# A four-layer graph kernel on eight cores: a new order of the first layers' work, and dummy products in the slicing stretch

## The chip, the cores and the metric

The kernel runs on the eight cores of one Trainium2 chip, each with its own share of the graphs and with no traffic between cores. The time is that of the slowest core, in device microseconds (us), as a median over runs. Each core has TensorE (PE), VectorE (DVE), ScalarE (ACT), GpSimd (POOL) and SyncE (SP, which here only issues DMAs); each engine works through its own list of instructions in order and waits on semaphores.

## The reference, cut to what matters

The input is x, 128 graphs of 64 nodes with 128 features, and a 0/1 matrix adj for each graph. Four layers follow, each added to x:

1. graph attention on layernorm(x): Wh = h W, scores from two vectors, masked by adj, softmax, product with Wh, ELU;
2. a mixture of experts on layernorm(x): one shared and eight private experts (128 to 512, Gelu, 512 to 128), each token weighted by the two best of eight routing probabilities;
3. a second graph attention, with leaky scores and a Gelu at its end;
4. a slicing layer on layernorm(x): softmax weights sw that spread each node over 64 slices for each of 8 heads, the slice tokens st, a two-way state-space scan with a gate over the 64 slice tokens ("hydra"), and back to nodes through sw and a last product.

```python
sw = softmax((xm @ W_slice.T + b_slice) / temp)          # xm = x @ W_x.T + b_x
st = einsum('bhnc,bhng->bhgc', fx, sw) / (sw.sum(2) + 1e-5)
```

The kernel multiplies W_x and W_slice once ("slicing weights"), so that the logits of sw come from x in one product.

## The kernel before, in words

**Tiles.** A core has 16 graphs, that is 1024 tokens in 8 tiles of 128, worked in two groups of 4 tiles. In the order strings below a step of the second group has a prime (A3'). Products that need more than bf16 are split: each operand is a bf16 "hi" and a bf16 "lo" rest, and three products (hi hi, hi lo, lo hi) are summed. Weights come in as float32 and are split on the chip.

**Two blocks.** The first block does layers 1 and 2 (function `first_layers`, with layer 3 of group 0 woven in), the second does the rest of layer 3 and the slicing layer (`slices_phase`). All engines meet between the blocks.

**Order.** There is no planner: each engine's order is written out by hand, as a string of step names for each engine in `FIRST_ORDER` and `LAST_ORDER`; `in_order` calls the functions of these names one after the other. A step with the same name on two engines is two halves of one thing, linked by semaphores.

**The front**, until the first expert starts, is one chain for group 0: A0 statistics (VectorE), A1 the rstd (GpSimd), A2 normalise, A3 transposes (TensorE) and their copy (ScalarE), A4 scores, A5 mask and row maximum (VectorE), E6 exponentials (ScalarE) with A6 the product Wh (TensorE) and its copy beside them, A7 transposes of the probabilities and their copy, A8 their product with Wh, A9 scale and the minimum with 0 for the ELU (line 807, into `ez`), A10 its exponential (ScalarE), A11 the ELU and the sum, B11 statistics, A12 moments and rstd, A13 normalise, A14 transposes, A15 routing logits and the split into `h2hi` (line 829, a cast) and `h2lo` (line 831), A16 the shift and the exponential of the routing. Then comes H-0.

**Experts.** H-e is the first product of expert e (12 matmuls of 512 columns, three for each of four banks) and on ScalarE two Gelus for each bank (lines 651 and 652: one gives `g_hi`, one stays in the bank); L-e on VectorE takes `g_lo` from the two; Y-e is the second product, T-e on VectorE adds it to X. H-e+1 needs the banks that L-e has read. Before H-e, W-e loads the expert's weights (SP), casts them to `w_hi` (VectorE, line 885) and subtracts for `w_lo` (GpSimd, line 429). SP loads expert e when `w_lo` of expert e-2 is done. On GpSimd, W-1 also waits until group 0 is normalised (A13), W-2 until both groups are.

**Weights of the last layer** are prepared beside this. P0-0: GpSimd centres W_x (line 486), TensorE multiplies (lines 634 and 636, float32). P1-1 to P1-3 (VectorE) divide and split the result. P5-k and P6-k split four slices of two weight matrices: a load (SP), one or two casts (ScalarE, P5 at line 726), a subtraction (GpSimd). P3-k and P7 split a bias row in three parts. K0 to K3 on SP are the first loads; A6 waits for five of them (semaphore `products`), one in K0 and four in K1.

**Dummies.** Hot-n issues n products of zeros with 512 bf16 columns into a bank that nobody reads; Warm-k issues some behind a semaphore (0: line 804, 1: line 813, 2: the moments of A12).

**The slicing stretch** in the second block: for each tile t, Fa-t (TensorE, two products in three parts, then row maximum and difference on VectorE), Fe-t (exponential on ScalarE, sum and scaling on VectorE and GpSimd, line 1435), Fb-t (32 float32 products), Fc-t and Ft-t (transposes), with C3' to C12' of layer 3 between them. DT, X, Z and S steps behind it are the hydra part.

```python
def Warm(_g, k):
    pe.wait_ge((s.z, s.x1, s.veps2)[k], 1)
    for _ in range((4, 5, 4)[k]):
        pe.matmul(psH[FFC - 1][:], m.zeros[:, 0:P], m.zeros[:], start=True, stop=True)
```

Of the kernel before, what the change touches and what calls it, by code (L numbers as in the profile page):

```python
# [71 lines left out]
def after(eng, sem, count):  # L72

    if count > 0:
# [1753 lines left out]
```

## Time and profile before

| what | value |
|---|---|
| time, median of 3 runs | 321.15 us (320.08 to 321.86) |
| the profiled execution: its time | 323.44 us |
| its span on the slowest core (first to last instruction) | 321.7 us |
| spans of the eight cores | 315.2 to 321.7 us |
| busy on the slowest core: TensorE | 292.2 us, 91% |
| VectorE | 241.3 us, 75% |
| ScalarE | 204.3 us, 64% |
| GpSimd | 100.0 us, 31% |

The busy shares are means over stages: in the expert stretch, a third of the span, ScalarE is busy nearly all the time, in the slicing stretch VectorE is. The matmul clock that a core was granted is given as a share of 2.4 GHz: 1.00 is 2.4 GHz, 0.50 is 1.2 GHz. Profiled instructions are printed with their start, their duration, the engine, the line, and in brackets the idle time ahead of them and what ended it.

### The profile page before, as it was taken

Reading aid. Unit: us, or ns where it says so; the run is one execution under the profiler, and the core shown is the slowest. Engines: PE = TensorE matmul, PEld = TensorE weight load, DVE = VectorE, ACT = ScalarE, POOL = GpSimd, SP = SyncE. Lnnn points to the kernel's source line nnn. Section 1 sums busy time; section 2 is a strip of 40 time slices with the busy share of each in tenths; the row PEclk is TensorE's granted clock in tenths of the full one; section 3 lists DMA queues with packets and bytes.
Section 4 is the critical chain, followed back from the end, with each engine's and each line's share of the span. In section 5 each row is a group of like instructions: output and inputs, shape, how many; then the busy total and the mean of one; then the engine's idle time right before and its main releaser. Section 6 shows DMA issues by size and latency. Waiting matters only on the chain.

```text
span 321.7 us, 7453 instructions; the slowest of 8 cores (315.2 to 321.7 us)
## 1 busy us (share of the span) xinstructions
PE 292.2 (91%) x2895; PEld 190.2 (59%) x2895; DVE 241.3 (75%) x624; ACT 204.3 (64%) x367; POOL 100.0 (31%) x113
## 2 busy tenths in 40 slices
...
DMA packets 8618, 12.00 MB, mean 37 GB/s; under 512 B 3771, under 2 KB 5317, under 8 KB 8582
## 3 DMA queue, kind: packets, MB, share of 16 engines
...
q8 instruction: 23, 0.38, 0.5%
q14 instruction: 13, 0.11, 0.1%
...
## 4 chain that ended last, share of the span: by engine, by line
PE 32%; DVE 12%; issue 4%; POOL 2%; ACT 1%; SPq 1%; DMA 1%; ACTq 0%; POOLq 0%; DVEq 0%
PE bank L1070 6%; PE bank L1072 6%; PE bank L1071 6%; PE bank L1251 2%; PE bank L1294 2%; PE bank L1308 2%; POOL swbd L1435 1%; PE bank L1231 1%; PE bank L1268 1%; PE bank L1200 1%; DVE cv L1565 1%; DVE U L1502 1%; DVE rowmax_d L1468 1%; SPq L1658 1%; PE bank L1135 1%
## 5 line engine op out<-in xcount | busy, mean ns | idle before, releaser
L651 ACT ACTIVATE g_hi<-bank,b 128x512 bf16<-128x512 f32 x72 | 52.0, 722 | 1.8 <-PE bank L531 1.5
L752 DVE TENSOR_TENSOR g_lo<-bank,g_hi 128x512 bf16<-128x512 f32 x72 | 46.2, 682 | 8.0 <-ACT bank L652 7.8
L652 ACT ACTIVATE bank<-bank,b 128x512 f32<-128x512 f32 x72 | 50.4, 700 | 0.0
L542 PE MATMUL bank<-w_hi,g_hi 128*128 128x128 bf16 x288 | 49.2, 219 | 0.5 <-DVE g_lo L752 0.5
L544 PE MATMUL bank<-w_hi,g_lo 128*128 128x128 bf16 x288 | 49.2, 219 | 0.0
L543 PE MATMUL bank<-w_lo,g_hi 128*128 128x128 bf16 x288 | 49.2, 219 | 0.0
L542 PEld LDWEIGHTS bank<-w_hi,g_hi 128*128 128x128 bf16 x288 | 28.2, 98 | 2.2 <-DVE g_lo L752 0.7
L543 PEld LDWEIGHTS bank<-w_lo,g_hi 128*128 128x128 bf16 x288 | 28.2, 98 | 1.5
L529 PE MATMUL bank<-h2hi,w_hi 128*128 128x512 bf16 x72 | 27.4, 380 | 1.7 <-DVE g_lo L752 1.4
L544 PEld LDWEIGHTS bank<-w_hi,g_lo 128*128 128x128 bf16 x288 | 28.2, 98 | 0.0
L531 PE MATMUL bank<-h2hi,w_lo 128*128 128x512 bf16 x72 | 27.3, 379 | 0.0
L530 PE MATMUL bank<-h2lo,w_hi 128*128 128x512 bf16 x72 | 27.3, 379 | 0.0
L1435 POOL TENSOR_TENSOR swbd<-em_d,rden_d 64x512 f32<-64x512 f32 x8 | 12.3, 1543 | 41.2 <-DVE rden_d L1482 41.2
L429 POOL TENSOR_TENSOR w_lo<-w_stage,w_hi 128x1024 bf16<-128x1024 f32 x9 | 19.5, 2171 | 16.4 <-DVE w_hi L885 15.3
L1444 POOL TENSOR_TENSOR xd<-xtok,fd 128x512 f32<-128x512 f32 x8 | 10.0, 1248 | 39.9 <-DVE attT_c L1612 39.9
L1427 POOL TENSOR_TENSOR delta<-diag,dtm 128x512 f32<-128x512 f32 x16 | 18.1, 1152 | 5.2 <-DVE dtm L1545 4.6
L768 DVE SCALAR_TENSOR_TENSOR X<-bank,mask,X 128x128 f32<-128x128 f32 x64 | 17.9, 341 | 1.6 <-PE bank L544 1.3
L1070 PE MATMUL bank<-UT_hi,inw_hi 128*128 128x512 bf16 x40 | 15.2, 380 | 0.0
L1072 PE MATMUL bank<-UT_hi,inw_lo 128*128 128x512 bf16 x40 | 15.2, 379 | 0.0
L1071 PE MATMUL bank<-UT_lo,inw_hi 128*128 128x512 bf16 x40 | 15.2, 379 | 0.0
L1070 PE MATMUL bank<-inw_hi,UT_hi 128*128 128x16 bf16 (+1 forms) x64 | 14.9, 277 | 0.0
L1071 PE MATMUL bank<-inw_lo,UT_hi 128*128 128x16 bf16 (+1 forms) x64 | 14.8, 275 | 0.0
...
## 6 DMA issues: line engine op xcount, KB each, us to landing
...
inw_stage<-in_in_wT SPq DMA_DIRECT2D x4, 584.0 KB, 5.4
...
```

The source lines that it names most:

```text
L529: pe.matmul(psH[k][:], m.w_hi[:, e, f], m.h2hi[:, at], start=True, stop=False)
L530: pe.matmul(psH[k][:], m.w_hi[:, e, f], m.h2lo[:, at], start=False, stop=False)
L531: pe.matmul(psH[k][:], m.w_lo[:, e, f], m.h2hi[:, at], start=False, stop=True).then_inc(c.hidden_ps, 1)
L542: pe.matmul(out, m.g_hi[e % 3][:, k, tok(t)], m.w_hi[:, e, d], start=(k == 0), stop=False)
L543: pe.matmul(out, m.g_hi[e % 3][:, k, tok(t)], m.w_lo[:, e, d], start=False, stop=False)
L544: last = pe.matmul(out, m.g_lo[e % 3][:, k, tok(t)], m.w_hi[:, e, d], start=False, stop=(k == FFC - 1))
L651: act.activation(m.g_hi[e % 3][:, k, :], psH[k][:], ACT.Gelu, bias=bias)
L652: act.activation(psH[k][:], psH[k][:], ACT.Gelu, bias=bias).then_inc(c.gelu, 1)
L752: dve.tensor_tensor(m.g_lo[e % 3][:, k, :], psH[k][:], m.g_hi[e % 3][:, k, :], ALU.subtract).then_inc(p.lo, 1)
L1070: pe.matmul(out, l_hi, r_hi, start=start, stop=False)
L1071: pe.matmul(out, l_hi, r_lo, start=False, stop=False)
L1072: return pe.matmul(out, l_lo, r_hi, start=False, stop=stop)
```

## The change

Only orders and dummies change; no product of the computation is added or taken away.

In the first block: on TensorE P0-0 moves from between Warm-0 and Warm-1 to behind H-1, the seven dummies ahead of A6 move behind it, K1 goes ahead of two dummies, the Warm groups have 5, 7 and 5 dummies instead of 4, 5 and 4, and H-3 goes ahead of A7', with Y-0 to Y-2 later. On ScalarE P5-0 moves from ahead of A16 to behind A7' (P6-0 goes ahead of E6'), P2-0 to the third Exp block, P5-3 ahead of C6. On GpSimd W-0 goes ahead of P0-0, W-1 ahead of A1', P0-0 behind W-2, and P5-0, P5-1 and P6-0 behind W-6. On VectorE W-1 moves into A9 to A11, W-2 behind A2', A0' behind A13, C10 and C11 one unit later. On SP K1 goes ahead of the first expert's load, the second expert's load ahead of K2, the loads P1-0, P6 and P5 ahead of W-3, and P5-3 to the end.

```diff
 FIRST_ORDER = {
-    "tensor": """Hot-12 Hot-1 Hot-1 K1 A3 A4 Hot-7 A6 A7 A8 Hot-5 Warm-0 P0-0 Warm-1 Warm-2 A14 A15 Hot-2 H-0 A3' H-1 Y-0 H-2 A4'
-        A6' Y-1 A18 A7' A8' A19 H-3 Y-2 H-4 Y-3 H-5 A14' Y-4 A15' H-6 Y-5 H-7 Y-6 H-8 Y-7 H-0' Y-8 A18' H-1' A19' Y-0'
+    "tensor": """Hot-12 K1 Hot-1 Hot-1 A3 A4 A6 Hot-7 A7 A8 Hot-5 Warm-0 Warm-1 Warm-2 A14 A15 Hot-2 H-0 A3' H-1 P0-0 A4' H-2 Y-0
+        A6' H-3 A7' A18 A8' A19 Y-1 Y-2 H-4 Y-3 H-5 A14' Y-4 A15' H-6 Y-5 H-7 Y-6 H-8 Y-7 H-0' Y-8 A18' H-1' Y-0' A19'
...
-    "scalar": """K0 A3 E6 A6 A7 A10 A14 A15 P5-0 A16 H-0 H-1 A3' H-2 E6' A6' M0 P3-0 A18 A7' P6-0 P5-1 A10' H-3 H-4 P3-1 H-5 A14'
-        P2-0 A15' P4-0 A16' H-6 H-7 H-8 P6-1 H-0' A18' H-1' P5-2 H-2' M0' C3 H-3' H-4' C6 P3-2 C7 H-5' C8 H-6' P5-3 H-7'
+    "scalar": """K0 A3 E6 A6 A7 A10 A14 A15 A16 H-0 A3' P3-0 H-1 H-2 P6-0 E6' A6' P3-1 A7' P5-0 A18 M0 P5-1 A10' H-3 H-4 H-5 A14'
+        P6-1 A15' H-6 A16' H-7 H-8 H-0' P4-0 P5-2 A18' H-1' H-2' P3-2 M0' C3 H-3' H-4' P2-0 P5-3 C6 H-5' C7 H-6' C8 H-7'
...
-    "gpsimd": """P1-0 P1-1 P1-2 P1-3 K0 A1 P0-0 P1-4 W-0 A12 A1' W-1 W-2 P1-5 W-3 P5-0 W-4 W-5 A12' P0-1 P6-0 W-6 W-7 W-8 P5-1 C1
-        C10 P6-1 P5-2 Z0 P5-3 P0-2 P4-0 P6-2 P6-3""",
+    "gpsimd": """P1-0 P1-1 P1-2 P1-3 K0 A1 W-0 A12 W-1 A1' W-2 P0-0 P1-4 P1-5 W-3 P0-1 W-4 W-5 A12' W-6 P0-2 P5-0 P5-1 P6-0 W-7
+        W-8 P6-1 C1 C10 P4-0 Z0 P5-2 P5-3 P6-2 P6-3""",
-    "vector": """K0 A0 A1 A2 A4 K1 A5 A4' W-0 A7 A9 A11 B11 A12 A0' A13 W-1 W-2 A15 A16 A1' P1-0 A17 A2' P1-4 L-0 R-0 W-3 L-1 A5'
+    "vector": """K0 A0 A1 A2 A4 K1 A5 W-0 A7 A9 W-1 A11 B11 A12 A13 A0' A15 A16 A1' A17 A2' W-2 P1-0 A4' L-0 R-0 P3-0 L-1 P1-1
...
-    "sync": """K0 W-0 K1 K2 W-1 K3 W-2 P5-0 P0-0 W-3 P6-0 P6-1 P5-1 W-4 P1-0 W-5 W-6 W-7 W-8 P5-2 P6-2 P5-3 P7-0 P1-1 P6-3""",
+    "sync": """K0 K1 W-0 W-1 K2 K3 W-2 P1-0 P6-0 P6-1 P5-0 P5-1 W-3 W-4 W-5 W-6 W-7 W-8 P6-2 P5-2 P6-3 P0-0 P7-0 P1-1 P5-3""",
...
-                for _ in range((4, 5, 4)[k]):
+                for _ in range((5, 7, 5)[k]):
```

In the second block a new step Keep-n on TensorE issues n dummy products into a bank that is overwritten later; 24 of them stand in the slicing stretch of group 0. They wait for nothing.

```diff
+            def Keep(_g, n):
+
+                for _ in range(n):
+                    pe.matmul(bk[5][:], m.h3hi[:, 0:P], m.h3hi[:, 0:GW], start=True, stop=True)
```

Their places in `LAST_ORDER`: 4 behind Fa-0, 5 behind Fa-1, 2 behind Fa-2, 2 behind C3', 1 behind Fa-3, 3 behind C8', 4 behind Fb-2, 3 behind Ft-2.

## Rows read from the trace of the kernel before

**Rows 1.** Cores: span from first to last instruction, mean granted clock.
```profile
core 0: 315.2 us, clock 1.000
core 1: 321.7 us, clock 0.968
```

**Rows 2.** Windows, core 1: length, busy PE PEld DVE ACT POOL, granted clock, DMA.
```profile
11.60:15.00 3.40, 1.31 (x9) 0.97 (x8) 0.87 (x2) 1.95 (x9) 0.73 (x1) 1.00 0.88 210
15.00:21.90 6.90, 5.97 (x20) 3.61 (x21) 1.94 (x4) 1.39 (x3) 4.01 (x6) 0.51 0.31 98
25.30:28.70 3.40, 3.40 (x10) 1.21 (x10) 2.13 (x6) 0.00 (x0) 0.00 (x0) 0.50 0.00 0
...
175.40:185.70 10.30, 9.25 (x99) 6.08 (x100) 6.60 (x20) 3.64 (x7) 1.01 (x1) 0.50 0.01 2
```

**Rows 3.** Timeline of ScalarE, first table load for Gelu: cores 0, 1, 6.
```profile
26.95 1.28 ACT L651 ACT_TABLE_LOAD   x1
32.33 1.28 ACT L651 ACT_TABLE_LOAD   x1
29.95 1.28 ACT L651 ACT_TABLE_LOAD   x1
```

**Rows 4.** Timeline of ScalarE, last Gelu of the experts: cores 0, 1.
```profile
137.79 0.70 ACT L652 ACTIVATE bank<-bank,b 128x512 f32<-128x512 f32 x1
143.22 0.70 ACT L652 ACTIVATE bank<-bank,b 128x512 f32<-128x512 f32 x1
```

**Rows 5.** Timeline of TensorE, front of core 1: A6, A7, Warm-1 with Warm-2, A14.
```profile
13.18 1.13 PE L580 MATMUL bank<-W,hT_a 128*128 128x128 f32 x8 [1.40 <-DMA W<-in_L_gnn_W]
15.07 1.09 PE L587 MATMUL bank<-ident,p_a 128*128 128x128 f32 x4 [0.77 <-ACT wh_a L673]
...
25.41 3.72 PE L621 MATMUL bank<-zeros 128*128 128x512 bf16 x9
28.97 0.60 PE L600 MATMUL bank<-ident,xh_a 128*128 128x128 f32 x4
```

**Rows 6.** Timeline of TensorE, front of core 0: P0-0, Warm-1 with Warm-2, A14.
```profile
18.94 2.00 PE L636 MATMUL bank<-W_sT,W_x 64*128 64x64 f32 x16
20.87 2.12 PE L621 MATMUL bank<-zeros 128*128 128x512 bf16 x9
23.53 0.66 PE L600 MATMUL bank<-ident,xh_a 128*128 128x128 f32 x4 [0.55 <-DVE xh_a L157]
```

**Rows 7.** Timelines: GpSimd W-0 and VectorE A9 on core 4, A9 on core 1.
```profile
16.12 2.13 POOL L429 TENSOR_TENSOR w_lo<-w_stage,w_hi 128x1024 bf16<-128x1024 f32 x1
17.09 1.45 DVE L807 TENSOR_SCALAR ez_a<-z_a 128x512 f32<-128x512 f32 x1
...
19.92 0.43 DVE L807 TENSOR_SCALAR ez_a<-z_a 128x512 f32<-128x512 f32 x1
```

**Rows 8.** Timeline of VectorE, core 0: A13, A15's cast, A16's shift.
```profile
22.36 1.12 DVE L157 TENSOR_SCALAR xh_a<-X,mv_a,rstd_a 128x128 f32<-128x128 f32 x4 [0.36 <-POOL rstd_a L421]
...
24.84 0.43 DVE L829 CAST h2hi<-hT_a 128x512 bf16<-128x512 f32 x1 [0.16 <-ACT hT_a L698]
...
26.13 0.19 DVE L851 TENSOR_TENSOR rw<-logits,top 128x32 f32<-128x32 f32 x1
```

**Rows 9.** Timeline of ScalarE, core 0: P5-0 and A16.
```profile
25.63 1.17 ACT L726 CAST inw_hi<-inw_stage 128x1168 bf16<-128x1168 f32 x1
26.70 0.23 ACT L708 ACTIVATE rw<-rw 128x32 f32<-128x32 f32 x1
```

**Rows 10.** Window of core 0: the expert stretch (columns as in rows 2).
```profile
28.20:138.50 110.30, 104.28 (x1154) 75.63 (x1153) 93.18 (x244) 107.94 (x196) 37.31 (x28) 1.00 0.20 63
```

**Rows 11.** DMA issues: KB each, median us from issue to landing.
```profile
inw_stage<-in_in_wT SPq DMA_DIRECT2D x4, 584.0 KB, 5.4
```

**Rows 12.** Timeline of TensorE, core 1: what follows the first and last gap.
```profile
152.00 0.38 PE L1070 MATMUL bank<-weff_hi,h3hi 128*128 128x512 bf16 x1 [1.50 <-DVE em_d L1473]
...
176.12 1.09 PE L1122 MATMUL bank<-ident,U 128*128 128x128 f32 x4 [1.09 <-DVE UT_lo L1511]
```

More of the change, by code:

```diff
@@ L86 @@
 FIRST_ORDER = {
-    "tensor": """Hot-12 Hot-1 Hot-1 K1 A3 A4 Hot-7 A6 A7 A8 Hot-5 Warm-0 P0-0 Warm-1 Warm-2 A14 A15 Hot-2 H-0 A3' H-1 Y-0 H-2 A4'
-        A6' Y-1 A18 A7' A8' A19 H-3 Y-2 H-4 Y-3 H-5 A14' Y-4 A15' H-6 Y-5 H-7 Y-6 H-8 Y-7 H-0' Y-8 A18' H-1' A19' Y-0'
-        H-2' Y-1' C3 H-3' C4 H-4' Y-2' H-5' Y-3' C6 Y-4' C8 H-6' Y-5' H-7' Y-6' H-8' C12 Y-7' Y-8'""",
-    "scalar": """K0 A3 E6 A6 A7 A10 A14 A15 P5-0 A16 H-0 H-1 A3' H-2 E6' A6' M0 P3-0 A18 A7' P6-0 P5-1 A10' H-3 H-4 P3-1 H-5 A14'
-        P2-0 A15' P4-0 A16' H-6 H-7 H-8 P6-1 H-0' A18' H-1' P5-2 H-2' M0' C3 H-3' H-4' C6 P3-2 C7 H-5' C8 H-6' P5-3 H-7'
-        H-8' C12 P6-2 P6-3""",
@@ L93 @@
-    "gpsimd": """P1-0 P1-1 P1-2 P1-3 K0 A1 P0-0 P1-4 W-0 A12 A1' W-1 W-2 P1-5 W-3 P5-0 W-4 W-5 A12' P0-1 P6-0 W-6 W-7 W-8 P5-1 C1
-        C10 P6-1 P5-2 Z0 P5-3 P0-2 P4-0 P6-2 P6-3""",
-    "vector": """K0 A0 A1 A2 A4 K1 A5 A4' W-0 A7 A9 A11 B11 A12 A0' A13 W-1 W-2 A15 A16 A1' P1-0 A17 A2' P1-4 L-0 R-0 W-3 L-1 A5'
-        R-1 P1-1 W-4 L-2 A7' A9' M2 W-5 T-0 T-1 A11' P3-0 L-3 B11' A12' T-2 L-4 A13' W-6 W-7 T-3 L-5 C4 A16' A15' T-4
-        W-8 L-6 A17' T-5 L-7 T-6 R-0' L-8 R-1' T-7 L-0' T-8 C0 P1-2 L-1' M2' C1 T-0' C2 P1-3 L-2' L-3' P3-1 C5 P2-0 L-4'
-        T-1' T-2' C7 T-3' L-5' T-4' C9 C10 L-6' T-5' C11 L-7' T-6' L-8' C12 T-7' T-8'""",
@@ L99 @@
-    "sync": """K0 W-0 K1 K2 W-1 K3 W-2 P5-0 P0-0 W-3 P6-0 P6-1 P5-1 W-4 P1-0 W-5 W-6 W-7 W-8 P5-2 P6-2 P5-3 P7-0 P1-1 P6-3""",
+    "tensor": """Hot-12 K1 Hot-1 Hot-1 A3 A4 A6 Hot-7 A7 A8 Hot-5 Warm-0 Warm-1 Warm-2 A14 A15 Hot-2 H-0 A3' H-1 P0-0 A4' H-2 Y-0
+        A6' H-3 A7' A18 A8' A19 Y-1 Y-2 H-4 Y-3 H-5 A14' Y-4 A15' H-6 Y-5 H-7 Y-6 H-8 Y-7 H-0' Y-8 A18' H-1' Y-0' A19'
+        H-2' Y-1' C3 H-3' C4 H-4' Y-2' C6 H-5' Y-3' Y-4' H-6' Y-5' C8 H-7' Y-6' H-8' C12 Y-7' Y-8'""",
+    "scalar": """K0 A3 E6 A6 A7 A10 A14 A15 A16 H-0 A3' P3-0 H-1 H-2 P6-0 E6' A6' P3-1 A7' P5-0 A18 M0 P5-1 A10' H-3 H-4 H-5 A14'
+        P6-1 A15' H-6 A16' H-7 H-8 H-0' P4-0 P5-2 A18' H-1' H-2' P3-2 M0' C3 H-3' H-4' P2-0 P5-3 C6 H-5' C7 H-6' C8 H-7'
+        H-8' C12 P6-2 P6-3""",
@@ new lines @@
+    "gpsimd": """P1-0 P1-1 P1-2 P1-3 K0 A1 W-0 A12 W-1 A1' W-2 P0-0 P1-4 P1-5 W-3 P0-1 W-4 W-5 A12' W-6 P0-2 P5-0 P5-1 P6-0 W-7
+        W-8 P6-1 C1 C10 P4-0 Z0 P5-2 P5-3 P6-2 P6-3""",
+    "vector": """K0 A0 A1 A2 A4 K1 A5 W-0 A7 A9 W-1 A11 B11 A12 A13 A0' A15 A16 A1' A17 A2' W-2 P1-0 A4' L-0 R-0 P3-0 L-1 P1-1
+        W-3 A5' W-4 L-2 R-1 W-5 A7' A9' M2 P1-2 T-0 A11' T-1 L-3 W-6 B11' A12' L-4 A13' T-2 T-3 L-5 A16' W-7 W-8 T-4 L-6
+        A15' A17' P3-1 T-5 L-7 T-6 R-0' L-8 R-1' L-0' T-7 P1-3 T-8 C0 C1 L-1' C4 M2' T-0' C2 L-2' P1-4 T-1' L-3' C5 L-4'
+        T-2' T-3' P2-0 L-5' C7 T-4' L-6' C9 T-5' C10 L-7' C11 T-6' L-8' C12 T-7' T-8'""",
```

9 lines of the change are left out of this document (2 added, 7 removed).

## The prediction

> **What bounds the kernel now.** I read the spans and clocks of the cores first, because the time is that of the slowest of eight. Core 0 ran at a granted clock of 1.000 (2.4 GHz) and spans 315.2 us; core 1, the slowest, had a mean of 0.968 and spans 321.7 [rows 1]. So 6.5 us of the time come from what differs between two cores that run the same program. Next, windows of core 1 show where the clock was down: 0.51 from 15.0 to 21.9 us, 0.50 (1.2 GHz) from 25.3 to 28.7 and from 175.4 to 185.7 [rows 2]. In front of the first drop TensorE was busy 1.31 of 3.40 us, with float32 instructions only.
>
> Then I cut the run in three by two marks on ScalarE. The table load ahead of the first expert's Gelu starts at 26.95 us on core 0, 32.33 on core 1, 29.95 on core 6 [rows 3]. The last Gelu starts at 137.79 and 143.22 on cores 0 and 1 [rows 4]. From mark to mark that is 110.84 and 110.89: the expert stretch is the same on both. From the last Gelu to the end of the span it is 177.41 and 178.48. So core 1 loses 5.38 us ahead of the experts, nothing in them, and only 1.07 behind them, although its clock is halved for 10 us there: in the slicing stretch most steps wait for VectorE and GpSimd.
>
> The 5.38 us in front are a late operand and a slow TensorE. On core 1 the A6 products wait 1.40 us for the load of a weight (the last releaser; the wait counts five loads, four of them issued behind the 512 KB of the first expert). A7 then starts at 15.07, 0.77 behind A6, for its operand from ScalarE. Later nine dummies take 3.72 us (0.41 each) and the transposes of A14 start only when they are done, at 28.97 [rows 5]. On core 0 the same nine take 2.12 us (0.24 each), and A14 follows VectorE after a wait of 0.55 [rows 6]. At full clock the dummies are free, at half clock they are on the path.
>
> **The change part by part**, on a core whose clock stays up (core 0's own times).
>
> *The front, TensorE.* The slicing-weight products (2.00 us for the sixteen small ones [rows 6], behind a bias product) leave the way from A8 to A14 and stand behind H-1, where TensorE waits for VectorE. They are float32; four more dummies, bf16 with 512 columns, take their place. At full clock this changes nothing, since A14 waits for VectorE: 0. At half clock the seventeen end no later than the products and thirteen do now. The seven dummies ahead of A6 move behind it: 7 x 0.24 = 1.7 us between A6 and A7. With the small loads now ahead of the first expert's, A6 can start right behind the mask, and the seven lie beside ScalarE's exponentials: 0. If A6 stays late they are on the path (a rival below). Two dummies now stand between K1 and A3: 0 where A3 waits for VectorE, 2 x 0.24, about 0.4, where the score vectors land late. I take 0.4.
>
> *The front, GpSimd and VectorE.* In the old order GpSimd centres the weights and only then makes w_lo of expert 0, so this runs into the ELU: on core 4 w_lo takes 2.13 us from 16.12 to 18.25, and the tensor_scalar of the ELU that starts at 17.09 ends only at 18.54, 1.45 us against 0.43 on core 1 [rows 7]. Now W-0 comes first and should be done by then. That gives back 1.0 on core 4 and nothing on core 1; on core 0 I take 0.3, between the ends.
> But W-1 moves ahead of A1' and starts as soon as xh is normalised: 22.36 + 1.12 = 23.48 on core 0. With 2.13 us it ends at 25.6, and h2hi wants to start at 24.84 [rows 8]. If h2hi is held as the tensor_scalar was, h2lo, the routing and the first Gelu are 0.76 later; if not, 0. The nearest row is the held one: 0.7.
> The Trainium skill ("SBUF — State Buffer", section "Who interferes with whom") says that casts are among the VectorE instructions that contend with GpSimd for a shared pair of ports, and that whichever starts first keeps it for its whole instruction. The trace shows this for a tensor_scalar; no row here shows a cast held. By the rule the 0.7 stands; without it the sum below would be 0.7 less.
> The two w_hi casts that fill VectorE's wait for A14 go elsewhere, W-1 into its wait for the exponential of the ELU; A0' takes their place. I cost this at 0, as VectorE waits there either way; if expert 1's weights landed late, A11 and all behind it would wait for them, but their load now goes ahead of the slicing loads.
>
> *ScalarE.* The cast P5-0 leaves the place ahead of A16. There it held the exponential of the routing, whose operand was ready at 26.13 + 0.19 = 26.32, until 26.70 [rows 8, 9]: -0.4. It goes into the expert stretch. It takes 26.70 - 25.63 = 1.07 us [rows 9], and ScalarE is busy 107.94 of 110.30 us there, TensorE 104.28 [rows 10]. Bounds: +1.1, or 0 if the 2.36 us of idle time take it up, or below that, to -1.3, since H-3 is now issued ahead of A7' and can remove waits for TensorE. The stretch is 98% full, so +1.1. The number of table loads is the same: each Exp block still has one Gelu behind it.
>
> *Loads.* SP puts the last in_w slice behind the three bias copies, which wait for ScalarE's third P3. Behind that wait stand the copies, the selector rows and this load, and P5-3 on ScalarE waits for it: 5.4 us to landing [rows 11] against two experts of Gelu in between, 0, at most about 1. The other loads are issued long ahead of their use: 0.
>
> *The slicing stretch.* Twenty-four dummies in eight gaps. On core 1 the eight gaps run from 1.50 us (four dummies) to 1.09 (three) [rows 12]; at 0.24 each the dummies fit, and they wait for nothing. At full clock: 0. Where the clock fell, they may keep it up: -1.07 on core 1, the difference above.
>
> Sum on an undisturbed core: +0.4 - 0.3 + 0.7 - 0.4 + 1.1 = +1.5, so core 0 goes from 315.2 to 316.7. On core 4 the same with -1.0 for -0.3 and 0 for 0.4 is +0.4. So without drops I expect cores near 316.8. I add 0.7, two thirds of one drop's 1.07 (an estimate), because one core in eight will still see one: slowest span 317.5. Around the span of 321.7 the profiled execution had 323.44 - 321.7 = 1.74 us: **319.2 us**. The profiled execution was 2.3 above the median of the runs (321.15) and its drops were bad ones; with fewer drops there is less to differ by, so I give 319.2 for the runs as well.
>
> Why should the drops go? Each drop on core 1 follows a stretch in which TensorE idled or did float32 products [rows 2]; the change takes such products out of the front and puts dense bf16 columns into the idle places. This is what rows bear out least.
>
> **Rivals.**
> *A, the drops only move.* Between the Warm groups TensorE is now idle where the slicing products were, so a core may still fall there. For: each Warm group waits for a step of VectorE, and nothing else stands between them. Against: the products removed are float32, and drops came behind those. Price: the slowest core loses in front what core 6 lost, 29.95 - 26.95 = 3.0: 315.2 + 1.5 + 3.0 + 1.74 = 321.4; no change.
> *B, slower: the seven dummies behind A6.* If the clock is already down when A6 ends, they take 7 x 0.41 = 2.9 us, and A7 wants to start 0.77 behind A6 [rows 5]: 2.1 later on the slowest core. With +1.1, +0.7 and -0.4 from above and the -1.07 of the slicing stretch, core 1 comes to 321.7 + 2.1 + 1.1 + 0.7 - 0.4 - 1.1 = 324.1, with 1.74 this is 325.8, and 2.3 less on the scale of the runs: 323.5. It decides as soon as A6 ends less than 2.9 us ahead of A7's other operands on a halved clock. Against: with its loads earlier, A6 no longer waits, and nothing idles ahead of it.
> *C, the fixed costs vanish.* The cast is absorbed (0), h2hi is not held (0), the score vectors are in time (0): 315.2 - 0.3 - 0.4 = 314.5, plus 0.7 and 1.74: 316.9.
> That the dummies do not hold the clock in the slicing stretch is worth 1.07 and lies inside the range.
>
> **How the numbers follow.** Forecast 0.50, A 0.27, B 0.12, C 0.11. A change under 0.5% (1.6 us) cannot be told from none: faster is below 319.5, slower above 322.8. The forecast's own range is 318 to 320.5; 0.34 of it is faster and 0.16 same. C is faster. A is same 0.21, and 0.03 on either side. B is slower 0.11, same 0.01. Faster 0.48, same 0.38, slower 0.14. The range reaches from C's value to just above A's: 316.9 to 321.9.
>
> **What would show it.** Clocks: cores at 0.99 or above, the slowest first table load near 27.5 instead of 32.3 (wrong: still over 30). P5-0: mark to mark 111.9 instead of 110.8 (wrong: 110.8 or less). Lock: h2hi longer than 0.43 us beside W-1. A6: no wait for a load, A7 no later behind A6 than before. ELU: the tensor_scalar back at 0.43. Slicing: no 0.5 between the last Gelu and 190 us, last Gelu to end 177.4 on all cores. The prediction fails if drops stay in front, or if the expert stretch gives the cast back.

## The result and the profile after

The changed kernel takes **335.51 us** (median of four executions; 334.04 to 335.62 and one of 370.61), the kernel before 321.22 on the same chip: ratio **1.0435 (95% interval 1.0392 to 1.0478)**, slower by 14.3 us. The forecast was 319.2 with a range to 321.9; it is missed by far more than the range. Executions in which some cores ran at a lower granted clock over a great part of the span (the 370.61 us) are left out of every ratio and interval here, while the times given are medians of all executions.

Cores of the kernel after (span, mean granted clock; compare [rows 1]):

```profile
core 0: 332.3 us, clock 0.974
core 1: 329.6 us, clock 0.984
core 2: 328.9 us, clock 0.984
...
core 6: 330.8 us, clock 0.985
```

The fastest core after is slower than the slowest before, so this is no matter of one disturbed core. The prediction's two marks say where: the first table load for a Gelu ([rows 3]) and the last Gelu ([rows 4]), cores 0 and 1, ScalarE's timeline (start, duration):

```profile
28.17 1.28 ACT L651 ACT_TABLE_LOAD   x1
26.87 1.28 ACT L651 ACT_TABLE_LOAD   x1
153.51 0.70 ACT L652 ACTIVATE bank<-bank,b 128x512 f32<-128x512 f32 x1
150.75 0.70 ACT L652 ACTIVATE bank<-bank,b 128x512 f32<-128x512 f32 x1
```

| us | core 0 before | after | core 1 before | after |
|---|---|---|---|---|
| front, to the first table load | 26.95 | 28.17 | 32.33 | 26.87 |
| expert stretch, mark to mark | 110.84 | **125.34** | 110.89 | **123.88** |
| of it, ScalarE idle | 2.36 | 15.42 | 2.31 | 13.85 |
| last Gelu to end of span | 177.41 | 178.79 | 178.48 | 178.85 |

On core 0 the differences are +1.22, +14.50 and +1.38: 17.1, the span's 332.3 - 315.2. In front the slowest first load is 28.17, where the forecast had 27.5. The expert stretch lost 13 to 14.5 us, and ScalarE, which sets its pace, now idles there. The profile's groups (busy, mean ns, idle time before them and its releaser) show it in one line, which before had 1.8 us idle:

```profile
L651 ACT ACTIVATE g_hi<-bank,b 128x512 bf16<-128x512 f32 x72 | 50.8, 705 | 8.6 <-PE bank L531 8.3
```

The Gelus wait for the first product of an expert. The timeline of ScalarE on core 3 (in brackets the idle time before and what ended it) shows four large gaps:

```profile
41.20 0.69 ACT L651 ACTIVATE g_hi<-bank,b 128x512 bf16<-128x512 f32 x1 [2.01 <-PE bank L531]
63.00 0.69 ACT L651 ACTIVATE g_hi<-bank,b 128x512 bf16<-128x512 f32 x1 [1.26 <-PE bank L531]
75.90 0.59 ACT L698 COPY hT_a<-bank 128x512 f32<-128x512 f32 x1 [2.92 <-PE bank L600]
80.80 0.19 ACT L703 COPY logits<-bank 128x32 f32<-128x32 f32 x1 [3.04 <-PE bank L607]
```

The first stands ahead of H-2. TensorE on core 3 around it:

```profile
33.64 0.38 PE L529 MATMUL bank<-h2hi,w_hi 128*128 128x512 bf16 x1 [1.89 <-DVE g_lo L752]
...
36.32 1.12 PE L634 MATMUL bank<-b_slice,end_row 1*128 1x512 f32 x2
37.37 2.00 PE L636 MATMUL bank<-W_sT,W_x 64*128 64x64 f32 x16
...
40.34 0.39 PE L529 MATMUL bank<-h2hi,w_hi 128*128 128x512 bf16 x1
```

TensorE waits 1.89 us *ahead of* H-1, for VectorE; *behind* H-1 there is no wait. P0-0 holds TensorE from 36.32 to 39.3, and H-2 is late.

The second gap, ahead of H-4, comes with a fall of the clock, while Y-1 runs (first row; columns as in [rows 2]). The three cores whose clock stays up between 52 and 61 us (2, 5 and 7) have no such gap.

```profile
54.80:58.20 3.40, 3.40 (x31) 3.17 (x30) 2.69 (x5) 3.37 (x6) 0.00 (x0) 0.50 0.00 0
70.10:75.00 4.90, 0.02 (x2) 0.00 (x1) 4.90 (x5) 2.88 (x6) 4.90 (x4) 1.00 0.22 87
75.30:78.70 3.40, 3.14 (x29) 2.77 (x28) 3.30 (x10) 1.82 (x3) 0.67 (x1) 0.50 0.38 66
```

The last two gaps stand at A14' and A15'. A14' (the transposes of the second group) waits 4.88 us for A13', the normalisation, which on VectorE takes four parts and 6.59 us; in the kernel before it took 1.11 (second fence).

```profile
75.00 0.87 PE L600 MATMUL bank<-ident,xh_a 128*128 128x128 f32 x4 [4.88 <-DVE xh_a L157]
...
68.35 6.59 DVE L157 TENSOR_SCALAR xh_a<-X,mv_a,rstd_a 128x128 f32<-128x128 f32 x4
```

```profile
62.90 1.11 DVE L157 TENSOR_SCALAR xh_a<-X,mv_a,rstd_a 128x128 f32<-128x128 f32 x4
```

What GpSimd does in those 6.59 us, and the parts of A13' seen singly:

```profile
66.21 2.13 POOL L429 TENSOR_TENSOR w_lo<-w_stage,w_hi 128x1024 bf16<-128x1024 f32 x1
68.27 0.96 POOL L481 MEMSET h3hi<- 128x1024 bf16 x1
69.16 0.96 POOL L482 MEMSET h3lo<- 128x1024 bf16 x1
70.08 4.78 POOL L497 TENSOR_TENSOR inw_lo<-inw_stage,inw_hi 128x1168 bf16<-128x1168 f32 x2
74.82 1.15 POOL L502 TENSOR_TENSOR wo_lo<-wo_stage,wo_hi 128x512 bf16<-128x512 f32 x1
...
68.35 1.85 DVE L157 TENSOR_SCALAR xh_a<-X,mv_a,rstd_a 128x128 f32<-128x128 f32 x1
...
72.51 2.43 DVE L157 TENSOR_SCALAR xh_a<-X,mv_a,rstd_a 128x128 f32<-128x128 f32 x1
```

Behind W-6 the new order puts GpSimd's steps P0-2 (two memsets), P5-0, P5-1 and P6-0 (subtractions) back to back; below they are called the late GpSimd steps. A13' starts with them. Of its four parts, 0.34 us each in the kernel before, two end with the second memset (the first after 1.85 us), one with the first subtraction and one with the second. This is the hold of [rows 7], several times in a row, and on the path.

The clock adds to it. TensorE idles through the hold (second row of the window fence above), and on each of the eight cores the granted clock is 0.50 for 3.4 to 6.8 us between 70.9 and 81 us (third row), so that Y-4, which stands ahead of A15', is slow as well. In the kernel before no core's clock fell between 58 and 150 us.

### The profile page after: what moved, and what is told of

Same layout as the page of the kernel before. It is cut to its first block, busy times and chain, and to the rows that moved or that the text cites. A ratio compares the mean times of both kernels' runs of the same rounds, so it can differ in the third digit from the quotient of the medians.

```text
span 332.3 us, 7470 instructions; the slowest of 8 cores (328.9 to 332.3 us)
## 1 busy us (share of the span) xinstructions
PE 294.3 (89%) x2885; PEld 193.3 (58%) x2923; DVE 250.3 (75%) x624; ACT 204.5 (62%) x367; POOL 100.6 (30%) x113
## 4 chain that ended last, share of the span: by engine, by line
PE 30%; DVE 12%; issue 5%; POOL 2%; ACT 1%; SPq 1%; DMA 1%; ACTq 0%; POOLq 0%; DVEq 0%
PE bank L1066 6%; PE bank L1067 5%; PE bank L1065 5%; PE bank L1251 2%; PE bank L1294 2%; PE bank L1308 2%; POOL swbd L1435 1%; PE bank L1231 1%; PE bank L1268 1%; PE bank L1200 1%; DVE cv L1565 1%; DVE U L1502 1%; DVE rowmax_d L1468 1%; SPq L1658 1%; PE bank L1130 1%
## 5 line engine op out<-in xcount | busy, mean ns | idle before, releaser
L651 ACT ACTIVATE g_hi<-bank,b 128x512 bf16<-128x512 f32 x72 | 50.8, 705 | 8.6 <-PE bank L531 8.3
L752 DVE TENSOR_TENSOR g_lo<-bank,g_hi 128x512 bf16<-128x512 f32 x72 | 46.7, 684 | 9.5 <-ACT bank L652 9.3
L542 PE MATMUL bank<-w_hi,g_hi 128*128 128x128 bf16 x288 | 51.5, 224 | 0.3 <-DVE X L768 0.2
L543 PE MATMUL bank<-w_lo,g_hi 128*128 128x128 bf16 x288 | 51.4, 224 | 0.0
L544 PE MATMUL bank<-w_hi,g_lo 128*128 128x128 bf16 x288 | 51.3, 224 | 0.0
L652 ACT ACTIVATE bank<-bank,b 128x512 f32<-128x512 f32 x72 | 49.1, 682 | 0.0
L542 PEld LDWEIGHTS bank<-w_hi,g_hi 128*128 128x128 bf16 x288 | 29.0, 101 | 2.5 <-issue 0.8
L544 PEld LDWEIGHTS bank<-w_hi,g_lo 128*128 128x128 bf16 x288 | 29.1, 101 | 0.0
L529 PE MATMUL bank<-h2hi,w_hi 128*128 128x512 bf16 x57 | 22.2, 390 | 4.2 <-DVE g_lo L752 3.8
L529 PEld LDWEIGHTS bank<-h2hi,w_hi 128*128 128x128 bf16 x72 | 7.1, 99 | 15.2 <-DVE g_lo L752 4.6
L1067 PE MATMUL bank<-inw_hi,UT_lo 128*128 128x16 bf16 (+1 forms) x63 | 14.3, 272 | 0.0
```

The costliest lines, as they stand in the source:

```text
L529: pe.matmul(psH[k][:], m.w_hi[:, e, f], m.h2hi[:, at], start=True, stop=False)
L542: pe.matmul(out, m.g_hi[e % 3][:, k, tok(t)], m.w_hi[:, e, d], start=(k == 0), stop=False)
L543: pe.matmul(out, m.g_hi[e % 3][:, k, tok(t)], m.w_lo[:, e, d], start=False, stop=False)
L544: last = pe.matmul(out, m.g_lo[e % 3][:, k, tok(t)], m.w_hi[:, e, d], start=False, stop=(k == FFC - 1))
L651: act.activation(m.g_hi[e % 3][:, k, :], psH[k][:], ACT.Gelu, bias=bias)
L652: act.activation(psH[k][:], psH[k][:], ACT.Gelu, bias=bias).then_inc(c.gelu, 1)
```

## The experiments

Two theories stood at the start: the late GpSimd steps hold VectorE; TensorE's new order (P0-0 behind H-1, H-3 ahead of A7') makes H-2 and H-4 late. Below, "stretch" is mark to mark as a median over the cores: 110.9 before, 124.3 after, with 2.4 and 14.3 us of idle ScalarE. In the diffs only the part of an order string that differs is given.

**The late GpSimd steps further back**, behind W-8 instead of W-6.

```diff
-W-6 P0-2 P5-0 P5-1 P6-0 W-7 W-8 P6-1
+W-6 W-7 W-8 P0-2 P5-0 P5-1 P6-0 P6-1
```

> The kernel after, with one edit on GpSimd: P0-2, P5-0, P5-1 and P6-0 stand behind W-8 instead of behind W-6. Theory 1 (these GpSimd instructions hold VectorE's normalise of A13'): the normalise of A13' falls from 6.6 us to about 1.1, TensorE's 4.9 us wait ahead of the transposes of A14' goes, and ScalarE's gaps ahead of H-6 (2.9 and 3.0 us on core 3) go with it; time 335.5 - 5 to 6 = about 330. Theory 2 (the gaps come from TensorE's new order, in which Y-1, Y-2 and Y-4 stand ahead of what ScalarE waits for): the normalise may shorten, but the gaps stay; time 334 to 336.

333.65 us (1.0403, 1.0377 to 1.0428); stretch 123.4. A13' is back at 1.52 us on core 7, and yet little is won. VectorE and ScalarE of core 7:

```profile
66.67 1.52 DVE L157 TENSOR_SCALAR xh_a<-X,mv_a,rstd_a 128x128 f32<-128x128 f32 x4
...
78.97 1.83 DVE L829 CAST h2hi<-hT_a 128x512 bf16<-128x512 f32 x1
80.84 2.77 DVE L831 TENSOR_TENSOR h2lo<-hT_a,h2hi 128x512 bf16<-128x512 f32 x1
...
90.43 0.69 ACT L651 ACTIVATE g_hi<-bank,b 128x512 bf16<-128x512 f32 x1 [4.54 <-PE bank L531]
97.95 0.69 ACT L651 ACTIVATE g_hi<-bank,b 128x512 bf16<-128x512 f32 x1 [2.50 <-PE bank L531]
```

The late GpSimd steps now stand beside A15' and hold the split into `h2hi` and `h2lo` (the two memsets run from 78.68 to 80.52, the subtractions from 80.48 to 85.86). The hold went with them. Neither theory foresaw that.

**TensorE's order back.** Y-0 to H-4 as before, P0-0 still behind H-1.

```diff
-H-1 P0-0 A4' H-2 Y-0 A6' H-3 A7' A18 A8' A19 Y-1 Y-2 H-4
+H-1 P0-0 Y-0 H-2 A4' A6' Y-1 A18 A7' A8' A19 H-3 Y-2 H-4
```

> The kernel after, with TensorE's order from Y-0 to H-4 put back as it was before (Y-0 ahead of H-2, Y-1 ahead of A18, H-3 behind A19, Y-2 behind H-3); P0-0 stays behind H-1, and all other engines keep the new order. Theory 1 (most of the loss is the held normalise): the gaps ahead of H-4 on ScalarE (1.3 and 0.6 us on core 3) go, the gap ahead of H-2 (2.0) stays, because P0-0 is still in front of it; time 333.5 to 334.5. Theory 2 (TensorE's order makes the loss): the gaps around H-6 go as well; time 326 to 330.

339.28 us (336.9 to 342.27; 1.0546, 1.0473 to 1.0619): slower still; stretch 126.7 in the profiled execution, the one of 342.27. The gap ahead of H-2 grew to between 3.6 and 6.9 us; those ahead of H-4 went, and one of 1.6 to 1.7 ahead of H-3 came on the three cores whose clock is down there (54 to 64 us). Both theories missed: with the other engines' new orders in place, TensorE's new order is not shown to be a cause by itself, and putting Y-0 behind H-2 is what made room for P0-0 ahead of it. Behind the last Gelu 4.4 us are lost as well (183.2 against 178.8): C11, a normalisation, takes 5.28 us there, across two GpSimd subtractions, and the transposes of C12 wait 3.71 us for it.

**No Keep.** The 24 dummies of the slicing stretch taken out.

```diff
-Fa-0 Keep-4 Fa-1 Keep-5 Fa-2 Keep-2 Fb-0 C3' Keep-2 C4'
+Fa-0 Fa-1 Fa-2 Fb-0 C3' C4'
...
```

> The kernel after, without the 24 Keep dummies in the slicing stretch. Theory 1 (the Keep dummies cost nothing and give little): from the last Gelu to the end of the span within 0.5 us of the kernel after on cores whose clock stays up, one or two drops to 1.2 GHz come back between the last Gelu and 30 us behind it, time 335 to 336.5. Theory 2 (the dummies lie in the way of the slicing products): last Gelu to end shorter by 1 us or more, time 334 or less.

334.57 us (1.0425, 1.0409 to 1.0444). From the last Gelu to the end 178.7 to 178.8 us on seven cores and 180.17 on core 6, where the clock was at half from 192.2 to 199.0; with Keep 178.7 to 178.8 on all. So the dummies cost nothing, and the time doesn't move. That they keep such a drop away is not shown: with Keep in place it comes on core 6 in the first experiment and, further down, on three cores with P0-0 behind H-2 and on one with P0-0 in the front (188 to 199 us, 180.0 to 180.2 to the end).

**The new front in the kernel before.** Its loads, dummies and K1 moved as in the change; P0-0 stays ahead of Warm-1, GpSimd centres behind W-0, and ScalarE's cast P5-0 stands behind H-0.

```diff
-K0 A1 P0-0 P1-4 W-0 A12
+K0 A1 W-0 P0-0 P1-4 A12
...
-K0 W-0 K1 K2 W-1 K3
+K0 K1 W-0 W-1 K2 K3
```

> The kernel before, with a part of the new front only: K1 ahead of the first expert's load and the second expert's load ahead of K2 on SP, K1 ahead of two dummies and the seven dummies behind A6 on TensorE, W-0 ahead of P0-0 on GpSimd, P5-0 behind H-0 on ScalarE; the slicing-weight products stay between Warm-0 and Warm-1, W-1 stays behind A1', the Warm groups keep 4, 5 and 4 dummies, the expert stretch keeps the old order. Theory 1 (the spread of the cores in front comes from the late load ahead of A6 and what follows it): first table load for Gelu at 26.5 to 28 us on all cores, expert stretch 111 to 112.5 us, slowest span 315 to 317.5, time 317 to 319. Theory 2 (it comes from the float32 slicing products between the Warm groups): some cores still reach the first table load at 30 us or later, time 320 to 322.

323.93 us (1.0074, 1.0045 to 1.0104). The stretch is 112.4, and 111.9 to 112.0 on the four cores whose clock stays up in it (3, 5, 6 and 7), so the front alone adds little to it (the cast P5-0, 1.1), but the first table loads spread from 26.98 to 33.35: W_x now lands behind W-1, its centring on GpSimd is late, and the front waits for P0-0. On core 3 P0-0 starts at 20.67 after 2.54 us of idle TensorE; the clock is half from 20.4 to 30.6.

**Short subtractions.** Kernel after with the subtractions of P5-0 and P5-1 over 8 of 1168 columns (the rest of `inw_lo` is set to zero in the front, so part of that weight's low half is left out).

```diff
-                pool.tensor_tensor(m.inw_lo[:, k, :], m.inw_stage[k % 2][:], m.inw_hi[:, k, :],
+                n = 8 if k < 2 else IN_PROJ
+                pool.tensor_tensor(m.inw_lo[:, k, 0:n], m.inw_stage[k % 2][:, 0:n], m.inw_hi[:, k, 0:n],
```

> The kernel after, with the GpSimd subtractions of P5-0 and P5-1 cut to 8 of 1168 columns (the other columns of these two low halves are set to zero by VectorE in the front and not computed, so the output lacks them); every order stays, the two memsets of P0-2 included. Theory 1 (GpSimd's subtractions hold VectorE, wherever they are put: moving them behind W-8 only moved the hold to h2hi, h2lo and the routing): the normalise of A13' takes 1.1 us, or about 2 more if the memsets hold it too, nothing is held later, ScalarE's gaps around H-6 fall from 6.6 us to under 2.5, and the time falls by 4 to 6 us, to 329.5 to 331.5. Theory 2 (the gaps are TensorE's, the hold is hidden behind its new order): less than 1.5 us gained, 334 or more.

331.34 us (1.0341, 1.031 to 1.0372); stretch 119.9, 4.4 less. A13' and the gap at the logits on core 3:

```profile
67.57 4.00 DVE L157 TENSOR_SCALAR xh_a<-X,mv_a,rstd_a 128x128 f32<-128x128 f32 x4
...
77.63 0.19 ACT L704 COPY logits<-bank 128x32 f32<-128x32 f32 x1 [3.45 <-PE bank L608]
```

The theory of the late GpSimd steps holds for this share; what is left of the 4.00 us stands beside W-6's subtraction, the memsets and P6-0.

**P0-0 behind A4'.** One place later.

```diff
-H-1 P0-0 A4' H-2
+H-1 A4' P0-0 H-2
```

> The kernel after, with the slicing-weight products P0-0 on TensorE behind A4' (ahead of H-2 no more), and the division P1-1 on VectorE behind A5'. Theory 1 (P0-0 behind H-1 makes H-2 late by 2.0 us, and the copy of A6' has 3 us of slack behind the exponentials of E6', so that it can take P0-0): the 2.0 us gap of ScalarE ahead of H-2 goes, none comes in its place before A7', time 333 to 334. Theory 2 (TensorE is full until H-4; P0-0 costs the same wherever it stands in this stretch): the gap ahead of H-4 grows by what H-2 gains, time 335 to 336.

335.56 us (1.0426, 1.0397 to 1.0454); the gap ahead of H-2 is 2.01 on core 3, as without the edit. A4' stands ahead of H-2 itself, so P0-0 was still ahead of H-2, and the run tells nothing about the theory it was meant for.

**P0-0 behind H-2.**

```diff
-H-1 P0-0 A4' H-2 Y-0
+H-1 A4' H-2 P0-0 Y-0
```

> The kernel after, with the slicing-weight products P0-0 on TensorE behind H-2, ahead of Y-0, and the division P1-1 on VectorE behind A5' (in e6 they still stood ahead of H-2). Theory 1 (P0-0 behind H-1 makes only H-2 late): the 2.0 us gap of ScalarE ahead of H-2 goes, and nothing comes in its place; the last Gelu ends 2 us earlier than in the kernel after. Theory 2 (TensorE is the bound from H-1 to H-4, and P0-0 is 3.05 us more for it): the gap ahead of H-2 goes, those up to H-4 grow by as much; the last Gelu within 0.7 us of the kernel after.

One execution: 333.98 us. The gap ahead of H-2 is gone, but A7', which had waited 0.61, is late:

```profile
50.04 0.77 ACT L688 ACTIVATE attT_a<-bank 64x256 f32<-64x256 f32 x2 [1.83 <-PE bank L587]
```

The stretch is 0.6 shorter in the median and 1.9 on core 3, whose clock this time stays up at 54 us. None of the three places tried behind H-1 is free for 3 us of float32 products.

**P0-0 in the front.** Kernel after with P0-0 back between the Warm groups (now 6, 9 and 1 dummies), its centring behind a wait for `x1`, its load early.

```diff
-Warm-0 Warm-1 Warm-2 A14 A15 Hot-2 H-0 A3' H-1 P0-0 A4'
+Warm-0 P0-1 Warm-1 P0-0 Warm-2 A14 A15 Hot-2 H-0 A3' H-1 A4'
```

> The kernel after, with the slicing-weight products P0-0 back in the front (as in e9: the bias product behind Warm-0, the sixteen products behind Warm-1, GpSimd's centring beside the statistics, the loads of K2 ahead of the second expert's); everything else keeps the new order. Theory 1 (P0-0 costs its 3.05 us on TensorE in the expert stretch): ScalarE's gaps ahead of H-2 and H-4 fall from 3.9 us together to under 1.5, first table load to last Gelu 121 to 122.5 us instead of 124 to 126, time 331.5 to 333. Theory 2 (the gaps are those of Y-1, Y-2 and the late L-0): under 1 us less, time 334.5 or more.

331.23 us (1.0353, 1.0304 to 1.0402); stretch 121.2, **3.1 less**; first loads at 27.28 to 27.89 against 26.76 to 28.17. The gaps ahead of H-2 and H-4 are gone, and so are the drops between 38 and 61 us that all but two cores of the kernel after had. So the 3.1 are P0-0 at full clock, 2.0 ahead of H-2, and what those drops cost. In the front the products lie in TensorE's waits, and A14 starts 0.3 us behind them. TensorE of core 3:

```profile
18.11 1.12 PE L634 MATMUL bank<-b_slice,end_row 1*128 1x512 f32 x2
21.28 2.00 PE L638 MATMUL bank<-W_sT,W_x 64*128 64x64 f32 x16
23.54 0.66 PE L601 MATMUL bank<-ident,xh_a 128*128 128x128 f32 x4
```

**The holds out.** The last kernel, with the short subtractions, and GpSimd's P0-2 (the memsets) behind P5-3; part of the low half of a weight is left out again.

```diff
-W-6 P0-2 P5-0 P5-1 P6-0 W-7 W-8 P6-1 C1 C10 P4-0 Z0 P5-2 P5-3 P6-2
+W-6 P5-0 P5-1 P6-0 W-7 W-8 P6-1 C1 C10 P4-0 Z0 P5-2 P5-3 P0-2 P6-2
```

> The kernel of e11 (slicing-weight products back in the front), in which GpSimd's subtractions of P5-0 and P5-1 are also cut to 8 of 1168 columns (the other columns of these low halves are set to zero and not computed, so the output lacks them) and the memsets of P0-2 go back behind P5-3. Theory 1 (the three are independent and, with the cast P5-0's 1.1 us, most of the 13 us lost in the expert stretch): the normalise of A13' takes 1.1 to 2.5 us, first table load to last Gelu 114 to 116.5 us, time 325 to 327.5. Theory 2 (what is left comes from VectorE's order, T-2 and T-3 behind the normalise, for which Y-4 and then A15' wait): ScalarE still idles 2 us or more ahead of the logits of A15', stretch 117 us or more, time 328 or more.

Ratio 1.0204 (1.0147 to 1.026, from two executions); stretch 115.0, another 6.3 less, idle ScalarE 5.3. No core's clock falls between 60 and 140 us any more, and the gap at the logits is 0.74. P6-0 and W-2 still stand where they stood. The late memset has a price of its own (core 0):

```profile
72.30 0.19 ACT L706 COPY logits<-bank 128x32 f32<-128x32 f32 x1 [0.74 <-PE bank L609]
...
146.35 0.58 ACT L277 CAST h3hi<-bank 127x512 bf16<-127x512 f32 x1 [2.87 <-POOL h3lo L482]
```

T-2 moved ahead of L-4 on VectorE as well:

```diff
-L-4 A13' T-2 T-3
+T-2 L-4 A13' T-3
```

> The kernel of e12, with T-2 on VectorE ahead of L-4 and A13' as it was before. Theory 1: under 0.7 us less than e12. Theory 2 (Y-4 waits for T-2): the wait ahead of Y-4 and ScalarE's gap ahead of the logits go, 1 to 2.5 us less than e12.

gave nothing: stretch 115.4, 328.2 us (1.0213, 1.0172 to 1.0253). So the 13.4 us of the stretch are 3.1 for P0-0 and 6.3 for the holds, each with the drops of the clock that went with it, 1.1 for P5-0, and 2.9 that stay spread over small waits.

**A version with both.** If the front is good and the stretch is bad, the old orders of the stretch with a new front should win: GpSimd, TensorE and VectorE as before from H-0 on, P0-0 in the front as above, P5-0 on ScalarE ahead of A14.

```diff
-K0 W-0 K1 K2 W-1 K3 W-2 P5-0
+K0 K1 W-0 K2 W-1 K3 P5-0 W-2
...
-A10 A14 A15 P5-0 A16
+A10 P5-0 A14 A15 A16
...
-K0 A1 P0-0 P1-4 W-0 A12 A1' W-1 W-2 P1-5
+K0 A1 W-0 P0-0 A12 A1' W-1 W-2 P1-4 P1-5
```

> The kernel before with every order of its expert stretch kept, and a front of its own: loads K1, W-0, K2, W-1, K3 and then P5-0 ahead of W-2; K1 ahead of the dummies and the seven dummies behind A6; on GpSimd W-0 first, then the centring of P0-0 behind a wait for the ELU's sum (beside the statistics), W-1 behind A1' as before; the bias product of P0-0 behind Warm-0 and its sixteen small products behind Warm-1, one dummy in Warm-2; the cast P5-0 on ScalarE in its idle time ahead of A14. Theory 1 (the front of the new order gains, its expert stretch loses): first table load for Gelu at 26.5 to 27.5 us on all cores, expert stretch 110.8 to 112.5, slowest span 314 to 316.5, time 316 to 318. Theory 2 (the products between the Warm groups bring the clock down in front wherever the loads land): two or more cores reach the first table load at 29 us or later, time 319 to 322.

321.25 us (1.0009, 0.9986 to 1.0032), profiled a second time 321.8. The stretch is 111.2 and the first loads lie between 27.05 and 29.14 (26.66 to 30.38 the second time), so no core reaches 32 any more; but in the first profile all are at half clock from 21 to 24 us on until 30 to 32.5. Core 0, windows (length, busy PE PEld DVE ACT POOL, granted clock, DMA):

```profile
17.00:21.00 4.00, 3.21 (x12) 0.90 (x9) 3.17 (x12) 1.79 (x2) 1.51 (x1) 1.00 0.66 195
21.00:28.00 7.00, 5.57 (x36) 5.20 (x37) 4.31 (x13) 0.59 (x1) 1.39 (x2) 0.51 0.00 0
```

The drop follows float32 products and idle time. More dummies (Warm 6, 9, 1 and two between A14 and A15) hold the clock there:

```diff
-                for _ in range((4, 5, 1)[k]):
+                for _ in range((6, 9, 1)[k]):
```

> The kernel of e7 with more dummies in the front: Warm-0 and Warm-1 have 6 and 9 instead of 4 and 5, and two more stand between A14 and A15, in TensorE's waits of 0.4, 0.8 and 0.7 us there. Theory 1 (the halved clock from 22 us on, which all cores of e7 showed, follows these waits and the float32 products between them): the clock falls later or on fewer cores, the first table load comes at 26.7 to 27.2 us where it stays up, the expert stretch stays 111.8, slowest span 314.5 to 316.5, time 316.5 to 318.5. Theory 2 (the float32 products alone bring it down): drops from 22 to 24 us on as in e7, time 320 to 322.

320.02 us (0.9988, 0.9963 to 1.0013). Core 0 with the same columns:

```profile
9.50:13.00 3.50, 2.98 (x26) 2.50 (x25) 1.72 (x5) 0.67 (x3) 0.00 (x0) 0.51 1.02 245
20.00:28.00 8.00, 7.47 (x53) 4.22 (x54) 7.27 (x27) 1.19 (x4) 2.90 (x2) 1.00 0.01 3
33.00:37.00 4.00, 3.89 (x11) 1.39 (x11) 3.75 (x12) 3.56 (x7) 3.92 (x11) 0.57 0.84 218
```

From 20 to 28 us it is 1.00, with the same float32 products in place, so these alone do not bring it down; now it falls at 9 to 13 us on three cores and at 31 to 37 on five (stretch 112.5). Three more kernels go after these: dummies ahead of A3, A4 and A6; then with them six dummies between H-0 and A3'; and Keep without either.

```diff
-Hot-12 K1 Hot-1 Hot-1 A3 A4 A6 Hot-7
+Hot-12 K1 Hot-4 A3 Hot-2 A4 Hot-2 A6 Hot-7
...
-A15 Hot-2 H-0 A3' H-1
+A15 Hot-2 H-0 Idle-6 A3' H-1
```

> The kernel of e9 with dummies in the first waits alone: four behind K1, two between A3 and A4, two between A4 and A6. Theory 1 (the drop at 9 us on three cores of e9 follows TensorE's waits there, and costs those cores 1 to 2.5 us): no drop at 9 us, first table load 26.5 to 27.5 us on all cores, the drops at 31 to 37 us stay; slowest span 316.5 to 317.5, time 318 to 319.3, a little under before. Theory 2 (dense dummies lead to a longer drop later, as on one half of the chip in e14): spans over 325 on some cores in most runs.

319.98 us (0.9977, 0.9951 to 1.0003): the drop at 9 us is gone, that at 32 to 36 stays on six cores.

> The kernel of e15 with six more dummies between H-0 and A3'. Theory 1: the drops at 31 to 37 us go as well, expert stretch 111.7 us on all cores, slowest span 315.5 to 316.5, time 317 to 318.3. Theory 2 (these six keep TensorE busy from 20 us to the end of the experts without a wait, and that is what leads to the long drop from 37 us on in e14): spans over 325 on some cores in most runs.

**319.55 us (0.9968, 0.9948 to 0.9988): the best version, 0.3% faster than before**, and the only one whose interval lies below 1. Spans go from 314.9 (core 4, clock 1.000) to 317.3 (core 0, 0.984). The stretch is 111.0; on three cores a drop remains at 50 to 54 us (112.1). Core 1 where the clock had fallen on others:

```profile
33.00:37.00 4.00, 4.00 (x47) 2.89 (x46) 3.79 (x12) 4.00 (x8) 3.84 (x13) 1.00 0.87 238
```

> The kernel of e9 with the 24 Keep dummies of the kernel after in the slicing stretch. Theory 1 (they take away the drops between the last Gelu and 30 us behind it, which cost only where one lasts 10 us): last Gelu to end within 0.2 us of e9 on most cores, no drop there, time 319 to 320.2. Theory 2 (they are in the way, or lead to the long drop): time 321 or more.

320.64 us (1.0003, 0.9982 to 1.0025): with Keep alone the drops behind the last Gelu fall from seven cores to three, but stand at 178 to 182 us, where one costs about 1 (178.2 to 178.6 from the last Gelu to the end, 177.3 to 177.5 on the others), and nothing is won.

**All dummies at once** (early, Idle-6 and Keep).

> The kernel of e9 with dummies in the waits that are left: four behind K1, two between A3 and A4, two between A4 and A6, six between H-0 and A3' (into a bank of the second products), and the 24 Keep dummies of the kernel after in the slicing stretch. Theory 1 (in e9 the three cores with a drop at 9 us lose 1 to 2.5 us in front, the five with a drop at 31 to 37 us lose 1.6 in the expert stretch, and the drops follow TensorE's waits just ahead): fewer drops at both places, first table load at 26.5 to 27.5 us, expert stretch 111.7 on nearly all cores, slowest span 315 to 316.5, time 316.8 to 318.3, under before. Theory 2 (the drops have another cause, or the dummies are in the way): spans of 317.5 and more, time 319.5 to 321.

334.96 us (333.13 to 336.38), and no ratio: in each of 8 executions two to six cores had a mean granted clock of 0.89 to 0.91. In the profiled one it is 0.81 from 37 to about 195 us on four cores. Spans and windows of a core with and one without:

```profile
core 0: 330.6 us, clock 0.910
core 4: 316.8 us, clock 0.995
...
40.00:190.00 150.00, 144.01 (x1381) 102.80 (x1380) 115.04 (x314) 115.93 (x212) 38.79 (x32) 0.81 0.10 32
40.00:190.00 150.00, 134.50 (x1493) 96.11 (x1514) 125.77 (x341) 123.56 (x225) 42.26 (x34) 0.99 0.11 35
```

The four cores without it, at clocks of 0.988 to 1.000, span 315.5 to 317.3, no less than the best version's 314.9 to 317.3.

## Why the prediction was wrong

By its own steps, in their order:

- *The marks.* They did their work: they put the whole loss into one part at the first reading of the result.
- *The front.* Near in size: first loads from 26.76 to 28.17 against "near 27.5" for the slowest. A6 no longer waits for a load. A7 follows it after 2.9 us on core 1 (10.28 and 13.18), not "no later than before" (1.89), but the seven dummies cost nothing there: A7 still waits 0.23 for ScalarE. Rival B, which put its price there, didn't occur. Of rival A one half came true: a drop remains in front on seven cores (24.9 to 30.9 us), at a place where it costs the first load little; core 0, the slowest, has another from 9.2 to 12.7.
- *The drops go.* **Failed as well.** "Clocks at 0.99 or above" missed (0.974 to 0.985). The sum kept one drop of 1.07 behind the last Gelu on one core; the kernel after has none there up to 190 us, but one to three on every core in the expert stretch behind 31 us, where the sum had none and six cores of the kernel before have none. With the two terms below out they are gone on six cores, so they are part of these terms' prices.
- *h2hi held by W-1.* Right: it takes 1.19 us against 0.43 [rows 8], +0.76 for a forecast of +0.7. VectorE and GpSimd of core 3:

```profile
23.68 2.13 POOL L429 TENSOR_TENSOR w_lo<-w_stage,w_hi 128x1024 bf16<-128x1024 f32 x1 [1.30 <-DVE xh_a L157]
24.89 1.19 DVE L829 CAST h2hi<-hT_a 128x512 bf16<-128x512 f32 x1 [0.59 <-ACT hT_a L698]
```

  It ends 0.27 us after w_lo does. Here the rule of the Trainium skill ("SBUF — State Buffer", section "Who interferes with whom") and the trace agree. The same section of the Trainium skill says that a VectorE instruction with two inputs in SBUF contends with a GpSimd instruction that reads SBUF. The trace agrees: h2lo, such a one, takes 2.77 us beside a subtraction (first experiment) and 0.69 in the front.
- *ELU.* Right: its tensor_scalar takes 0.43 on all cores.
- *P0-0 "behind H-1, where TensorE waits for VectorE", 0.* **Failed, 3.1 us** (P0-0 in the front, against after), of which 2.0 are the gap ahead of H-2 at full clock. The wait stands ahead of H-1; behind it P0-0 makes H-2 late, and so ScalarE. The prediction had the number that forbids the 0: TensorE busy 104.28 of 110.30 in [rows 10]. It used that share for P5-0 and not for P0-0.
- *The late GpSimd steps.* **Not costed at all, and the largest term: 6.3 us** (the holds out, against P0-0 in the front; the short subtractions alone 4.4 against after). The sum priced W-1 against h2hi and the old hold in the ELU by [rows 7], but it did not carry the same question to P0-2, P5-0, P5-1 and P6-0, whose new place behind W-6 is just ahead of A13'. Nor to W-2, which now runs beside A4': the mask takes 2.12 us there (0.29 in the kernel before) and L-0, behind it on VectorE, starts only at 32.81 on core 3, 5.40 behind the first table load (3.90 before):

```profile
30.62 2.12 POOL L429 TENSOR_TENSOR w_lo<-w_stage,w_hi 128x1024 bf16<-128x1024 f32 x1 [1.91 <-DVE w_hi L885]
30.77 2.12 DVE L790 TENSOR_SCALAR keep_a<-adj_a 128x256 f32<-128x256 int32 x1
32.81 2.47 DVE L752 TENSOR_TENSOR g_lo<-bank,g_hi 128x512 bf16<-128x512 f32 x4
```

- *P5-0.* Out of the front and into the stretch as forecast: ScalarE is 1.4 busier there, 1.1 of it this cast (the front in the kernel before: 111.9 to 112.0 against 110.9 on cores whose clock stays up; the forecast had 111.9). The lower bound, that H-3 ahead of A7' takes waits away, did not come true.
- *Keep.* No 0.5 between the last Gelu and 190 us, as forecast; whether the dummies did it is open (no Keep, above). But "last Gelu to end 177.4" missed by 1.4: C10 and C11 are one unit later on VectorE, and C12 waits for them (core 3; in the kernel before it did not wait). C11, the writing of `xh_c` (L157, from 147.55 us on core 3), is itself held, by the subtraction of P5-2: it takes 3.18 us against 2.09 before, and 1.11 where nothing holds it. The line shows C12 waiting for it.

```profile
150.79 0.66 PE L238 MATMUL bank<-ident,xh_c 128*128 128x128 f32 x4 [1.63 <-DVE xh_c L157]
```

- *The rivals and the range.* All three put their price in the front or in known terms; none was "the new order of GpSimd's work stalls the second group". In their sums B has 2.3 taken off for the scale of the runs and A, with drops as bad, has not (319.1 on that scale). So the range of 316.9 to 321.9 bounded the terms that were in the sum, while the missing one was larger than all of them.

What stays open: some 3 us of small waits in the stretch (5.3 us of idle ScalarE with the holds out, against 2.4 before) were not taken apart further. Nor was the price of the drops parted from that of the waits they came with.
